# Newton step of the norms as four GpSimd operations, their guard as a VectorE operation of two tensors, and another order of the work on every engine

## The diff under test

The three VectorE operations of the Newton step become four on GpSimd. GpSimd's list here uses operations of two tensors, so the constant 1.5 becomes a tensor; the bias of the exponential goes from 8 to 7.5 times ln 2, so that the guess and the result come out divided by the square root of two and the step needs no factor -0.5; the q tables, multiplied by two, take the scale up again. The guard takes its constant from a tensor too. The lists of all five engines have another order, and one more frame stands ahead of the loop. The diff leaves out the names of the tensors and semaphores and the later part of TensorE's list.

```diff
@@ -30,15 +30,15 @@
 HPC = 8
 CH = HPC * DH
 KQ = 4
-AHEAD = 2
+AHEAD = 3
 LOADED = 3
 WO_LOADS = 64
 MASKED = -1.0e25
 EPS = 1e-5
 RMS_SCALE = float(D) ** -0.5
-POOL_SETUP = 5
+POOL_SETUP = 7
 LN_SCALE = 65536.0
-LN_BIAS = 8.0 * float(np.log(2.0))
+LN_BIAS = 7.5 * float(np.log(2.0))
 QK_SCALE = 8.0
 ATT1_SCALE = float(D) ** -0.5
 CR = 4
@@ -73,6 +73,8 @@
         neg_half = sb("neg_half", [P, HPC])
         eps = sb("eps", [P, HPC])
         ln_bias = sb("ln_bias", [P, 1])
+        three_halves = sb("three_halves", [P, 1])
+        tiny = sb("tiny", [P, 1])
 
         x = sb("x", [P, NT, D])
@@ -487,6 +491,18 @@
                 nc.gpsimd.tensor_tensor(both, both, rn[:, 2 * i * HPC:(2 * i + 2) * HPC, None].to_broadcast([P, 2 * HPC, DH]),
                                         ALU.mult).then_inc(rot_done, 1)
 
+            def newton(q, s):
+                tile = q * 2 + s
+                pool.wait_ge(y0_done, tile + (1 + CR))
+                nc.gpsimd.tensor_tensor(nt[:], z0[:], z0[:], ALU.mult).then_inc(na_done, 1)
+                pool.wait_ge(na_done, tile + (1 + CR))
+                nc.gpsimd.tensor_tensor(nt[:], nt[:], n2g[:], ALU.mult).then_inc(nb_done, 1)
+                pool.wait_ge(nb_done, tile + (1 + CR))
+                nc.gpsimd.tensor_tensor(nt[:], three_halves[:, 0:1].to_broadcast([P, KQ * HPC]), nt[:], ALU.subtract).then_inc(nc_done, 1)
+                pool.wait_ge(nc_done, tile + (1 + CR))
+                pool.wait_ge(rot_done, tile * 2 + CR)
+                nc.gpsimd.tensor_tensor(rn[:], nt[:], z0[:], ALU.mult).then_inc(rn_done, 1)
+
@@ -514,7 +530,7 @@
             def frame(q):
                 ahead, new, one, two = (has(q + 1), has(q), has(q - 1), has(q - 2))
                 if one:
-                    rotary_sum(q - 1, 1, 3)
+                    newton(q - 1, 1)
                     rotate(q - 1, 1, 0)
                     rotate(q - 1, 1, 1)
                 if new:
@@ -523,19 +539,16 @@
                     normalise(q - 1, 0)
                 if new:
                     rotary_sum(q, 0, 1)
-                if two:
-                    ffn_residual(q - 2)
-                if new:
+                    load_x(q, 1)
+                    newton(q, 0)
                     rotate(q, 0, 0)
+                    rotary_sum(q, 0, 2)
                 if two:
                     ffn_rstd(q - 2)
+                if new:
+                    rotary_sum(q, 0, 3)
                 if ahead:
                     load_x(q + 1, 0)
-                if new:
-                    rotary_sum(q, 0, 2)
-                    rotary_sum(q, 0, 3)
-                if ahead:
-                    load_x(q + 1, 1)
                 if new:
                     rotate(q, 0, 1)
                     rotary_sum(q, 1, 0)
@@ -544,9 +557,11 @@
                     normalise(q - 1, 1)
                 if new:
                     rotary_sum(q, 1, 2)
+                    rotary_sum(q, 1, 3)
                 if two:
                     ffn_gated(q - 2, 0)
                     ffn_gated(q - 2, 1)
+                    ffn_residual(q - 2)
 
             def guess_exp(q, s):
                 act.wait_ge(ln_done, q * 2 + (s + 1 + CR))
                 act.wait_ge(rn_done, q * 2 + (s + CR))
-                nc.scalar.activation(y0[:], ln2[:], ACT.Exp, scale=-0.5, bias=ln_bias[:]).then_inc(y0_done, 1)
+                nc.scalar.activation(z0[:], ln2[:], ACT.Exp, scale=-0.5, bias=ln_bias[:]).then_inc(y0_done, 1)
@@ -730,63 +745,65 @@
 
             def frame(q):
                 ahead, new, one, two = (has(q + 1), has(q), has(q - 1), has(q - 2))
-                if new:
-                    square(q, 0, 0)
-                if one:
-                    exps(q - 1, 0)
-                if new:
-                    square(q, 0, 1)
+                if two:
+                    o_copy(q - 2, 1)
                 if one:
                     t_copy(q - 1, 1, 0)
-                if two:
-                    o_copy(q - 2, 1)
                 if new:
                     square(q, 0, 2)
                     square(q, 0, 3)
                 if one:
                     t_copy(q - 1, 1, 1)
+                if new:
+                    guess_log(q, 0)
+                if one:
                     t_copy(q - 1, 1, 2)
+                if new:
+                    guess_exp(q, 0)
                 if two:
                     ffn_y_copy(q - 2)
-                if new:
-                    guess_log(q, 0)
-                    guess_exp(q, 0)
                 if one:
                     t_copy(q - 1, 1, 3)
+                    pt_copy(q - 1, 0)
                 if two:
                     ffn_squares(q - 2)
                 if new:
                     v_copy(q, 0)
-                if one:
-                    pt_copy(q - 1, 0)
-                if new:
                     y_copy(q, 1)
                     t_copy(q, 0, 0)
                     square(q, 1, 0)
+                    square(q, 1, 1)
                     t_copy(q, 0, 1)
-                    square(q, 1, 1)
                 if one:
                     exps(q - 1, 1)
+                if new:
+                    t_copy(q, 0, 2)
+                if one:
+                    o_copy(q - 1, 0)
+                if new:
+                    t_copy(q, 0, 3)
+                    square(q, 1, 2)
                 if ahead:
                     y_copy(q + 1, 0)
                 if new:
-                    t_copy(q, 0, 2)
-                if one:
-                    o_copy(q - 1, 0)
-                if new:
-                    square(q, 1, 2)
-                    t_copy(q, 0, 3)
                     square(q, 1, 3)
                 if two:
                     ffn_gelu(q - 2)
                 if new:
                     v_copy(q, 1)
+                if one:
+                    pt_copy(q - 1, 1)
+                if new:
                     guess_log(q, 1)
                     guess_exp(q, 1)
+                if ahead:
+                    square(q + 1, 0, 0)
                 if two:
                     ffn_h_copy(q - 2, 0)
-                if one:
-                    pt_copy(q - 1, 1)
+                if new:
+                    exps(q, 0)
+                if ahead:
+                    square(q + 1, 0, 1)
                 if two:
                     ffn_h_copy(q - 2, 1)
 
@@ -935,17 +952,8 @@
 
             def guard(q, s):
                 dve.wait_ge(red_done, (q * 2 + s) * 2 + (2 + CR))
-                nc.vector.tensor_scalar(n2g[:], n2[:], 1e-24, None, ALU.max).then_inc(guard_done, 1)
-
-            def newton(q, s):
-                tile = q * 2 + s
-                dve.wait_ge(y0_done, tile + (1 + CR))
-                nc.vector.scalar_tensor_tensor(out=nt[:], in0=y0[:], scalar=-0.5, in1=y0[:], op0=ALU.mult, op1=ALU.mult).then_inc(na_done, 1)
-                dve.wait_ge(na_done, tile + (1 + CR))
-                nc.vector.tensor_tensor(nt[:], nt[:], n2g[:], ALU.mult).then_inc(nb_done, 1)
-                dve.wait_ge(nb_done, tile + (1 + CR))
-                dve.wait_ge(rot_done, tile * 2 + CR)
-                nc.vector.scalar_tensor_tensor(out=rn[:], in0=nt[:], scalar=1.5, in1=y0[:], op0=ALU.add, op1=ALU.mult).then_inc(rn_done, 1)
+                dve.wait_ge(rn_done, q * 2 + (s + CR))
+                nc.vector.tensor_tensor(n2g[:], n2[:], tiny[:, 0:1].to_broadcast([P, KQ * HPC]), ALU.max).then_inc(guard_done, 1)
 
@@ -1003,22 +1011,21 @@
             def frame(q):
                 ahead, new, one, two = (has(q + 1), has(q), has(q - 1), has(q - 2))
                 if new:
-                    norms(q, 0, 0)
-                    products(q, 0, 2, layer_of(q))
-                if two:
-                    update(q - 2, 1)
-                if new:
                     norms(q, 0, 1)
                     guard(q, 0)
+                if two:
+                    update(q - 2, 1)
+                if new:
+                    products(q, 0, 2, layer_of(q))
                     products(q, 0, 3, layer_of(q))
-                    newton(q, 0)
+                if one:
+                    maxima(q - 1, 1)
                 if two:
                     dve.wait_ge(w1_in, layer_of(q - 2) * 32 + 32)
                     ffn_gate(q - 2, 0)
                     dve.wait_ge(w1_in, layer_of(q - 2) * 32 + 32)
                     ffn_value(q - 2, 0)
                 if one:
-                    maxima(q - 1, 1)
                     shifted(q - 1, 1)
                 if new:
                     products(q, 1, 0, layer_of(q))
@@ -1032,23 +1039,23 @@
                 if new:
                     products(q, 1, 2, layer_of(q))
                     products(q, 1, 3, layer_of(q))
+                    maxima(q, 0)
                     norms(q, 1, 0)
                     norms(q, 1, 1)
-                if one:
-                    update(q - 1, 0)
-                if new:
                     guard(q, 1)
-                    maxima(q, 0)
-                    newton(q, 1)
                     shifted(q, 0)
```

(153 more changed lines are left out.)

8 lines of the change are left out of this document (1 added, 7 removed).

## The computation

```python
def l2norm(t):
    return t / jnp.maximum(jnp.linalg.norm(t, axis=-1, keepdims=True), 1e-12)

def attn_layer(x, Wqkv, qs, ksc, Wo):          # 16 heads of 64, window 32
    q, k, v = jnp.split(x @ Wqkv, 3, -1)
    q, k, v = (sh(q), sh(k), sh(v))
    q = l2norm(q) * qs
    k = l2norm(k) * ksc
    q = q * cos * scale + rotate_half(q) * sin * scale
    k = k * cos * inv + rotate_half(k) * sin * inv
    out = local_attention(q, k, v)             # softmax over own and previous window
    return out.transpose(0, 2, 1, 3).reshape(b, n, INNER) @ Wo

def ffn_layer(x, g, bln, W1, b1, W2, b2):
    a, gate = jnp.split((layernorm(x) * g + bln) @ W1 + b1, 2, -1)
    return a * jax.nn.gelu(gate, approximate=False) @ W2 + b2

for i in range(6):
    x = attn_layer(shift_tokens(x), ...) + x
    x = ffn_layer(shift_tokens(x), ...) + x
```

## The kernel as it stood

| | |
|---|---|
| time, median of 3 runs (lowest, highest) | 3364.69 us (3362.95, 3371.83) |
| time of the profiled execution; its span | 3367.3 us; 3365.5 us |
| busy share: TensorE, VectorE, ScalarE, GpSimd | 96%, 77%, 71%, 74% |
| granted TensorE clock, mean of the span | 0.984 |
| one frame: 2900 us (400 to 3300) hold 2844 matmuls of `turn`, 32 in a frame | 32.6 us |
| `rotate` on GpSimd (L487), 384 times | 1903 ns each; 415.5 us idle before it, nearly all for the Newton step's end on VectorE |

### Its profile

One profiled execution on the slowest core, in us unless ns is written; L12 is line 12 of the kernel. 1 busy time (PEld: TensorE's weight loads), 2 busy tenths in 40 slices (PEclk: granted clock), 3 DMA queues, 4 the chain that ended last, 5 costly groups with the idle time before them and its releaser, 6 DMA issues. The chain is left out here.

```text
span 3365.5 us, 161808 instructions
## 1 busy us (share of the span) xinstructions
PE 3244.6 (96%) x64406; PEld 2382.4 (71%) x64406; DVE 2574.7 (77%) x3610; ACT 2387.6 (71%) x4352; POOL 2484.7 (74%) x2081
## 2 busy tenths in 40 slices
PE   5589999999999999999999999999999999999996
PEld 4247777777777777777777777777777777777775
DVE  5268787787878778787787878778787877878784
ACT  2257777777777777777777777777777777777774
POOL 2567777777777777777777777777777777777773
PEclk8789999999999999999999999999999999999998
DMA  5022222232222232222222222222222222222221
GB/s 143 27 64 64 62 62 58 59 91 61 65 62 59 58 84 68 62 65 60 59 76 76 60 62 65 58 78 74 59 63 62 62 70 82 58 59 64 63 60 50
DMA packets 156366, 221.85 MB, mean 66 GB/s; under 512 B 31099, under 2 KB 56841, under 8 KB 156325
## 3 DMA queue, kind: packets, MB, share of 16 engines
q1 hardware_dynamic: 156324, 221.31, 24.6%
HBM read 28.20 MB, written 4.24 MB: 10 GB/s over the span
## 5 line engine op out<-in xcount | busy, mean ns | idle before, releaser
L487 POOL TENSOR_TENSOR rsum<-rsum,rn 128x1024 f32<-128x1024 f32 x384 | 726.7, 1903 | 415.5 <-DVE rn L948 415.4
L479 POOL TENSOR_TENSOR rsum<-prod 128x512 f32<-128x512 f32 x768 | 971.8, 1276 | 40.1 <-DVE prod L925 28.3
L925 DVE TENSOR_TENSOR prod<-gp,tables 128x1024 f32<-128x1024 f32 x768 | 920.0, 1218 | 58.1 <-ACT sq L655 44.5
L1207 PE MATMUL gp<-wqkv,yT 128*128 128x512 f32 x1536 | 800.2, 603 | 1.5 <-DVE prod L925 0.9
L655 ACT ACTIVATE sq<-gp 128x512 f32<-128x512 f32 x768 | 459.6, 598 | 171.0 <-PE gp L1207 146.4
L493 POOL TENSOR_TENSOR pr<-pr,pinv 128x1024 f32<-128x1024 f32 x192 | 365.2, 1902 | 211.4 <-DVE pinv L971 211.4
L663 ACT ACTIVATE qT<-tp 128x512 f32<-128x512 f32 x384 | 229.3, 597 | 394.3 <-PE tp L1217 394.0
L1217 PEld LDWEIGHTS tp<-ident,rsum 128*128 128x128 f32 x3072 | 368.6, 142 | 163.0 <-ACT qT L663 63.6
L932 DVE TENSOR_REDUCE n<-sq 128x16 f32<-128x1024 f32 x384 | 457.2, 1211 | 23.6 <-ACT sq L655 23.6
L1217 PE MATMUL tp<-ident,rsum 128*128 128x128 f32 x3072 | 468.9, 276 | 5.4 <-POOL rsum L487 4.0
L1262 PEld LDWEIGHTS zp<-wo,oT 128*128 128x128 f32 x3072 | 375.3, 193 | 92.4 <-issue 91.7
(11 more groups left out here) (234 smaller groups left out, 4826.6 us busy)
## 6 DMA issues: line engine op xcount, KB each, us to landing
vw<-v SPq DMA_DIRECT2D x1152, 128.0 KB, 2.3
vw<-v SPq DMA_DIRECT2D x576, 64.0 KB, 2.0
wqkv<-in_L_ffn_Wqkv SPq DMA_DIRECT2D x24, 256.0 KB, 3.6
wqkv<-in_L_ffn_Wqkv SPq DMA_DIRECT2D x6, 512.0 KB, 4.4
wo<-in_L_ffn_Wo SPq DMA_DIRECT2D x24, 128.0 KB, 2.9
x<-in_L_attn_x SPq DMA_DIRECT2D x4, 512.0 KB, 8.0
out<-x SPq DMA_DIRECT2D x4, 512.0 KB, 4.5
vw<-in_L_ffn_W SPq DMA_DIRECT2D x1, 2046.0 KB
```

What stands on the lines that cost most here:

```text
L479: nc.gpsimd.tensor_tensor(rsum[:, c].rearrange("p (h x d) -> p h x d", x=2, d=DH // 2), straight, crossed[:, :, ::-1, :], ALU.add).then_in ...
L487: nc.gpsimd.tensor_tensor(both, both, rn[:, 2 * i * HPC:(2 * i + 2) * HPC, None].to_broadcast([P, 2 * HPC, DH]), ALU.mult).then_inc(rot_do ...
L925: nc.vector.tensor_tensor(prod[:, c % 2].rearrange("p (w h d) -> p w h d", w=2, d=DH), G[c % 2][:, None, :].to_broadcast([P, 2, CH]).rearr ...
L1207: last = mm(G[c % 2], yT[:, s, 0:P], wqkv[:, CHUNK_COL[c]:CHUNK_COL[c] + CH], start=True, stop=True)
```

## On the chip

The edit cost 1.2% of the run time.

The changed kernel takes 3407.7 us (median of 4 runs, 3399.7 to 3411.7); the kernel before takes 3367.8 us beside it. The ratio is 1.0116, with a 95% interval of 1.0091 to 1.0141: slower by 40 us. The profiled execution took 3406.1 us, with a span of 3404.3 us and a mean granted clock of 0.984, as before.

What follows compares the result with a forecast made beforehand. TensorE was taken to bound the frames, busy 33.00 of 33.00 us, so only hidden pauses could be won: 0.15 us a frame over about 94 frames, 14 us, taking 3364.7 to about 3350 us; range 3326 to 3384 us.

Steps and rivals of the forecast that it cites:

- the pauses between TensorE's groups: On TensorE, three or four places a frame, some 0.3 to 0.4 us of 32.6 us; better order takes part.
- a guard that comes earlier and costs nothing: VectorE's guard comes earlier, and the rotation with it, because the second half of the norms no longer waits behind two products.
- The products behind the update: Products 2 stand behind norms and residual update; projection chunk 4 may find its bank late by a few tenths of a microsecond.
- its strongest opposite: Chunk 4 waits for products 2 by 0.35 us every frame, old pauses go: 0.2 us more, 3384 us; slower 0.27.
- the likeliest case: Whole kernel: 0.15 us less a frame over about 94 frames, 14 us, to about 3350 us; chance of faster 0.50.
- the gain of the order: On TensorE, a better order takes part of the hidden pauses; 0.15 us less a frame expected.
- the chain of four: On GpSimd, a norm's four dependent small operations take about 1.5 us: 0.19 us each, the next starting about 0.22 us later.
- VectorE's relief: Six VectorE operations of about 0.19 us leave each frame; a faster norm chain does not shorten the frame by itself.

## Review

### Why the prediction was wrong

**Forecast and outcome.** Forecast was a gain of about 14 us, 0.15 us a frame of the pauses between TensorE's groups, which a better order and an earlier norm chain were to remove. The kernel became 40 us slower (1.0116, 1.0091 to 1.0141), and its frame 0.31 us longer.

**The main cause is the guard's place in the new order.** It now stands where GpSimd has an operation under way, and VectorE's guard waits for that operation's end: 753 ns on average instead of 220 ns, and 0.96 us instead of 0.18 us for the first tile of a frame. With the guard as a reduction, which ran in 0.22 us beside the same GpSimd operation, the changed kernel took 3385.2 us instead of 3407.7 us. That is 22.5 of the 40 us. The wait reaches TensorE through VectorE's own list: the residual update and products 2 stand behind the guard, and chunk 4 of the projection, which writes the bank that products 2 read, starts 0.05 to 0.06 us after their end in every frame. With the reduction chunk 4 comes 0.23 us earlier, counted from GpSimd's operation, and the frame is 0.23 us shorter. A second path runs over ScalarE: the logarithm waits 1.87 us for the guard, the copy of a turn stands behind the logarithm, and the turn that needs this copy starts 0.19 us late. By the trace products 2 are the later of the two; no run separated them.

**The failed step: a guard that comes earlier and costs nothing.** The prediction said that the guard comes earlier, and the rotation with it. So they do: against the frame's block of scores (1615.63 us before, 1636.87 us after) the first tile's guard starts 2.2 us earlier and its rotation 1.1 us. But the prediction had no term for what GpSimd does at the new place, and so put the guard's wait at nothing. Before, the guard of the first tile fell into a time in which GpSimd was idle, since it waited 2.50 us for VectorE's Newton step. The same list that called the guard earlier put it beside a GpSimd operation, and it took 0.96 us. Putting the old form back (one tensor and a constant) changed nothing, 3407.7 us, so it is the place and not the operation of two tensors. The sign stood in the trace before: the guard of the second tile took 0.26 us instead of 0.18 us there, and ended 0.03 to 0.04 us behind a GpSimd operation in every frame. The Trainium skill, in "SBUF — State Buffer", section "Who interferes with whom", says that VectorE and GpSimd share a pair of ports, that a VectorE instruction in a two-port mode, or with two SBUF inputs beside a GpSimd instruction that reads SBUF, is held off by a GpSimd instruction that began first, and that on this chip a reduction never is. The traces here agree: both forms of the guard ended 0.04 to 0.05 us behind GpSimd's operation, and the reduction took 219 to 222 ns in all 192 cases.

**The products behind the update: the right worry, wrongly weighed.** The prediction named as its strongest opposite that chunk 4 of the projection would wait for products 2 by 0.35 us, and gave it 3384 us. It does wait, but the likeliest case held only the gain of the order and not this cost of it. Ahead of chunk 4 the changed kernel loses 0.19 us before the turn and 0.13 us behind it (the turn gives way after 0.56 us and not 0.43 us), 0.32 us in all. That this is near 0.35 us is luck, since about 0.22 us of it go with the guard's wait. With the reduction 0.10 us stay there (the turn gives way after 0.53 us), and in both kernels chunk 4 gives way after 0.97 us and not 0.86 us: about 0.2 us a frame that are the order's own. That the kernel with the reduction came out at 3385.2 us is no proof of the 3384 us either: its frame is 0.08 us longer than before (32.74 against 32.66 us), not 0.2 us, which over some 93 frames is 7 us. Since more pauses than that came in, others of the old order must have gone, as the prediction hoped; but the gain of 0.15 us a frame did not come even without the guard's wait.

**The Newton step on GpSimd: its length came out, its room was not there in the old order.** The prediction put the chain of four at about 1.5 us; from the end of the exponential to the rotation it is 1.53 us, against 0.84 us with the step on VectorE. In part that is luck: an operation takes 0.24 to 0.25 us and not 0.19 us, and the pause behind it 0.08 to 0.18 us and not 0.22 us. The chain was judged harmless. In the old order it is not: with these operations and the old lists the kernel took 3437.7 us, since the feed-forward part's inverse root stands behind the rotation on GpSimd and a chunk of TensorE waited for it already before; with one operation in place of the four it took 3371.1 us. In the new order it is harmless: the changed kernel with one operation in place of four took 3403.4 us, with the same frame (32.96 against 32.97 us). So the new order does take the longer chain, 67 us in the old one, off the path; but it brings waits of its own that come to 40 us, and more than half of them are the guard's.

**VectorE's relief bought nothing**, as the prediction had it. In the old order, with the Newton step off VectorE and one GpSimd operation in its place, the kernel took 3371.1 us beside 3369.6 us for the kernel before. In the changed kernel VectorE is hardly relieved: six operations of about 0.19 us went, and the two guards of a frame take 1.07 us more.

**What stays open.** Of the 40 us, 22.5 us are the guard's and about 7 us the rest of the longer frame. The remaining 10 us lie partly in the start and the end: over the first four frames the changed kernel takes 131.3 us against 128.8 us, and behind the last block of scores 54.6 us against 52.1 us, each read from one trace. No run took these apart, and the frame's other pauses were only read, apart from one, which moved to the next chunk when its copy was put ahead.

### What to carry to other kernels

A small operation's duration in a trace holds for what the neighbour engine did at that time: before a VectorE operation is moved, find what GpSimd has under way at the new place, and read a VectorE operation that keeps ending with a GpSimd operation as a wait, although the profile counts it as busy. Where the operation cannot be moved, another form may not wait: here a reduction over pairs of a value and a constant did the maximum in 0.22 us. When a step goes to another engine or another place, follow what stands behind it in that engine's list as far as the next release of a buffer, since that, and not the step's own consumer, may be the last to arrive; both the guard in the new order and the Newton step in the old one cost their time in this way.

### What the runs showed of the hardware

The wait shows as busy time: the guard's 32 elements took 0.19 us in the changed kernel where GpSimd had nothing under way, and up to 1.24 us beside a GpSimd operation, with hardly any idle time in front of it (13.9 us in 176). The guard ended 0.04 us behind the operation under way even where GpSimd's next one, a copy, had begun by then (the copy began at 1633.01, the rotary sum ended at 1633.07, the guard at 1633.11). A reduction of 64 elements beside a rotary sum took 0.22 us, and the products, which read a PSUM bank and a table, kept their 1.21 to 1.23 us beside GpSimd's operations. On GpSimd an operation on 32 elements took 0.24 to 0.25 us, and the next that needs its result began 0.32 to 0.42 us after its start.
